# Keys and queries turned by f32r products with a unit matrix in place of fp32 transpositions

### What does this kernel compute?

```python
q = rms_norm(x @ Wq + bq, gq).reshape(b, -1, n, d)
k = rms_norm(ctx_txt @ Wk + bk, gk).reshape(b, -1, n, d)
v = (ctx_txt @ Wv + bv).reshape(b, -1, n, d)
k_img = rms_norm(ctx_img @ Wk_img + bk_img, gk_img).reshape(b, -1, n, d)
v_img = (ctx_img @ Wv_img + bv_img).reshape(b, -1, n, d)
img_x = _attend(q, k_img, v_img)
txt_x = _attend(q, k, v, k_mask)
out = (txt_x + img_x).reshape(b, -1, n * d)
return out @ Wo + bo
...
x = x + xattn(_layernorm(x), ctx_2048, ...)
x = x + ffn(_layernorm(x), ...)
```

### What does the change do?

`Qtok` and `Ktok` are declared as f32r, and a copy of the unit matrix in f32r (`idr`) is made once. The transpositions of the two become products with `idr` as the moving operand. Operations that read or write the tiles elsewhere get a cast of the view where it is needed.

```diff
--- before.py
+++ after.py
@@ -794,8 +794,9 @@
             return sctx.enter_context(nc.semaphore("s_" + n))
 
         KT, QX1, QX2 = sb("KT", [P, HP, NT * P], F32R), sb("QX1", [P, HP, SQ], F32R), sb("QX2", [P, HP, SQ], F32R)
-        Ktok = [sb(f"Ktok_{j}", [P, NT, HEADS, BLOCK]) for j in range(2)]
-        Qtok = [sb(f"Qtok_{j}", [P, QT, HEADS, BLOCK]) for j in range(2)]
+        Ktok = [sb(f"Ktok_{j}", [P, NT, HEADS, BLOCK], F32R) for j in range(2)]
+        Qtok = [sb(f"Qtok_{j}", [P, QT, HEADS, BLOCK], F32R) for j in range(2)]
+        idr = sb("idr", [P, P], F32R)
         Vx = [sb(f"Vx_{j}", [P, S, HEADS, HD + 1]) for j in range(3)]
         PT = sb("PT", [P, 8, 2, 2, SQ])
         ctxT = [sb(f"ctxT_{j}", [P, S, 2, P]) for j in range(2)]
@@ -892,14 +893,14 @@
                 def rest(b):
                     Q, K = Qtok[b % 2], Ktok[b % 2]
                     pool.wait_ge(hiq_done, b + 1)
-                    pool.tensor_scalar(Q[:, :, :, 32:48], Q[:, :, :, 0:16], 1.0, 0.0, ALU.mult, ALU.add).then_inc(qtok_done, 1)
-                    pool.tensor_tensor(Q[:, :, :, 16:32], heads(q[:]), Q[:, :, :, 0:16], ALU.subtract).then_inc(qtok_done, 1)
+                    pool.tensor_scalar(Q[:, :, :, 32:48], Q[:, :, :, 0:16].bitcast(F32), 1.0, 0.0, ALU.mult, ALU.add).then_inc(qtok_done, 1)
+                    pool.tensor_tensor(Q[:, :, :, 16:32], heads(q[:]), Q[:, :, :, 0:16].bitcast(F32), ALU.subtract).then_inc(qtok_done, 1)
                     pool.wait_ge(hik_done, b + 1)
-                    pool.tensor_scalar(K[:, :, :, 16:32], K[:, :, :, 0:16], 1.0, 0.0, ALU.mult, ALU.add).then_inc(ktok_done, 1)
-                    pool.tensor_tensor(K[:, :, :, 32:48], heads(kf[:]), K[:, :, :, 0:16], ALU.subtract).then_inc(ktok_done, 1)
+                    pool.tensor_scalar(K[:, :, :, 16:32], K[:, :, :, 0:16].bitcast(F32), 1.0, 0.0, ALU.mult, ALU.add).then_inc(ktok_done, 1)
+                    pool.tensor_tensor(K[:, :, :, 32:48], heads(kf[:]), K[:, :, :, 0:16].bitcast(F32), ALU.subtract).then_inc(ktok_done, 1)
 
                 for t in Ktok + Qtok:
-                    pool.memset(t[:, :, :, 48:64], 0.0).then_inc(zeroed, 1)
+                    pool.memset(t[:, :, :, 48:64].bitcast(F32), 0.0).then_inc(zeroed, 1)
                 for slot in range(FIRST, LAST):
                     for b, _ in due(slot + 1, "xn"):
                         norm(b)
@@ -949,8 +950,9 @@
                     for i in range(2):
                         hp = 2 * gr + i
                         for qt in range(QT):
-                            ins = pe.transpose(o[:, i * SQ + qt * P:i * SQ + (qt + 1) * P],
-                                               Qtok[b % 2][:, qt, 2 * hp:2 * hp + 2, :].rearrange("p h e -> p (h e)"), idf[:])
+                            ins = pe.matmul(o[:, i * SQ + qt * P:i * SQ + (qt + 1) * P],
+                                            Qtok[b % 2][:, qt, 2 * hp:2 * hp + 2, :].rearrange("p h e -> p (h e)"), idr[:],
+                                            start=True, stop=True)
                     ins.then_inc(filled(what, b, gr), 1)
 
                 def keys_turned(b, hp):
@@ -958,8 +960,9 @@
                         pe.wait_ge(ktok_done, 2 * b + 2)
                     o = take(pe, "kt", b, hp)
                     for k in range(NT):
-                        ins = pe.transpose(o[:, k * P:(k + 1) * P],
-                                           Ktok[b % 2][:, k, 2 * hp:2 * hp + 2, :].rearrange("p h e -> p (h e)"), idf[:])
+                        ins = pe.matmul(o[:, k * P:(k + 1) * P],
+                                        Ktok[b % 2][:, k, 2 * hp:2 * hp + 2, :].rearrange("p h e -> p (h e)"), idr[:],
+                                        start=True, stop=True)
                     ins.then_inc(filled("kt", b, hp), 1)
 
                 def rows_turned(b):
@@ -1159,6 +1162,8 @@
                 def extras():
                     dve.wait_ge(g["m_in"], 48)
                     dve.wait_ge(zeroed, 4)
+                    dve.wait_ge(g["q_in"], 48)
+                    c.did(dve.tensor_copy(idr[:], idf[:]))
                     c.link(dve.tensor_copy(lenf[:], g["len"][:]))
                     c.link(dve.tensor_scalar(mask[:], kpos[:], lenf[:, 0:1], NEG, ALU.is_ge, ALU.mult))
                     for t in Ktok:
@@ -1170,7 +1175,7 @@
                         c.did(dve.tensor_copy(t[:, :, :, HD:HD + 1], spread(spread(g["vmask"][:, 0:S], 2, HEADS), 3, 1)))
                     c.did(dve.memset(bank(O_BANK), 0.0))
                     for t in Qtok:
-                        ins = dve.memset(t[:, :, :, ONES:IMAGE], 1.0)
+                        ins = dve.memset(t[:, :, :, ONES:IMAGE].bitcast(F32), 1.0)
                     ins.then_inc(ext_done, 1)
 
                 def bias_ready():
@@ -1220,7 +1225,7 @@
                     for i in range(QT):
                         c.did(dve.scalar_tensor_tensor(q[:, i, :], q[:, i, :], rs[:, i:i + 1], g["gq"][:], ALU.mult, ALU.mult))
                     c.need(c.n)
-                    dve.tensor_copy(Qtok[b % 2][:, :, :, 0:16].bitcast(F32R), heads(q[:])).then_inc(hiq_done, 1)
+                    dve.tensor_copy(Qtok[b % 2][:, :, :, 0:16], heads(q[:])).then_inc(hiq_done, 1)
 
                 def prime_keys(b, ks):
                     for k in ks:
@@ -1229,7 +1234,7 @@
 
                 def high_keys(b):
                     c.need(c.n)
-                    dve.tensor_copy(Ktok[b % 2][:, :, :, 0:16].bitcast(F32R), heads(kf[:])).then_inc(hik_done, 1)
+                    dve.tensor_copy(Ktok[b % 2][:, :, :, 0:16], heads(kf[:])).then_inc(hik_done, 1)
 
                 def maxima(b, u):
                     n, hp, qt = 16 * b + u, u // 2, u % 2
@@ -1242,8 +1247,8 @@
                     dve.wait_ge(m_free, 16 * b + 4 * gr + 4)
                     src, rows = mx[:, :, 4 * gr:4 * gr + 4, :], Qtok[b % 2][:, :, 4 * gr:4 * gr + 4, IMAGE:S_ROWS]
                     high, low = [rows.rearrange("p t h (w j) -> p t h w j", j=2)[:, :, :, :, j] for j in range(2)]
-                    c.link(dve.tensor_copy(high.bitcast(F32R), src))
-                    dve.tensor_tensor(low, src, high, ALU.subtract).then_inc(minus_done, 1)
+                    c.link(dve.tensor_copy(high, src))
+                    dve.tensor_tensor(low, src, high.bitcast(F32), ALU.subtract).then_inc(minus_done, 1)
 
                 def divide(b, gr):
                     dve.wait_ge(ot_full, 6 * b + gr + 1)
```

### What did one profiled run look like?

How to read it: one execution, slowest core, us unless ns; L and a number is a source line. 1 busy time by engine, 2 the same in 40 slices (tenths; PEclk the granted TensorE clock), 3 DMA queues, 4 the chain that set the end, 5 groups by cost and what they waited for, 6 DMA issues and landing times.

```text
span 1036.2 us, 13171 instructions
## 1 busy us (share of the span) xinstructions
PE 898.9 (87%) x5229; PEld 581.5 (56%) x5260; DVE 565.5 (55%) x1257; ACT 317.4 (31%) x546; POOL 128.0 (12%) x113
## 2 busy tenths in 40 slices
PE   1447989897989897877398999999999999999996
PEld 1224655555555554553277756666666666666664
DVE  1267676868685868661796225353535343535333
ACT  0114656565656565653144010000000000000000
POOL 1031111202030202000551000010101010101000
PEclk9968999999999999996699999999999999999999
DMA  4300000000000000000401501212112030403001
GB/s 155 102 25 26 2 26 1 27 1 26 2 27 1 2 1 1 2 1 1 129 1 34 128 12 34 62 38 46 54 32 68 8 92 1 99 1 66 1 21 61
DMA packets 20059, 36.62 MB, mean 35 GB/s; under 512 B 3560, under 2 KB 14056, under 8 KB 18968
## 3 DMA queue, kind: packets, MB, share of 16 engines
q1 hardware_dynamic: 19848, 34.67, 12.8%
q10 hardware_dynamic: 144, 1.05, 0.3%
HBM read 32.30 MB, written 3.41 MB: 34 GB/s over the span
## 4 chain that ended last, share of the span: by engine, by line
PE 39%; DVE 10%; issue 2%; ACT 0%; DVEq 0%
PE psum L1617 11%; PE psum L1659 10%; PE psum L1608 3%; PE psum L1640 3%; PE psum L1642 3%; PE psum L1648 2%; DVE mu_w L1908 2%; PE psum L1590 2%; PE psum L1633 1%; PE psum L1575 1%; PE psum L1600 1%; DVE xhi L1828 1%; DVE x L1945 1%; DVE hh L1934 1%; PE psum L1609 1%
## 5 line engine op out<-in xcount | busy, mean ns | idle before, releaser
L1077 ACT ACTIVATE s_PT<-psum 128x1024 f32<-128x1024 f32 x128 | 131.5, 1027 | 98.5 <-PE psum L923 97.0
L1795 ACT ACTIVATE sg<-psum 128x512 f32<-128x512 f32 x32 | 19.1, 597 | 396.0 <-PE psum L1642 396.0
L1659 PE MATMUL psum<-DW,hh 128*128 128x256 f32 x512 | 121.4, 380 | 5.1 <-DVE hh L1934 3.1
L1238 DVE TENSOR_REDUCE s_mx<-psum 128x2 f32<-128x514 f32 x128 | 88.2, 689 | 52.6 <-PE psum L937 52.3
L1945 DVE SCALAR_TENSOR_TENSOR x<-psum,sums,x 128x256 f32<-128x256 f32 x128 | 56.0, 479 | 109.1 <-PE psum L1659 109.1
L1659 PEld LDWEIGHTS psum<-DW,hh 128*128 128x128 f32 x512 | 97.3, 191 | 31.8 <-issue 14.4
L937 PE MATMUL psum<-s_KT,s_QX 49*128 49x512 f32 x256 | 65.9, 512 | 39.7 <-DVE s_mx L1239 39.7
L1239 DVE TENSOR_REDUCE s_mx<-psum 128x2 f32<-128x510 f32 x128 | 86.8, 679 | 0.0
L1013 PE MATMUL psum<-s_PT,s_Vx 128*17 128x256 f32 x1280 | 85.7, 419 | 1.1 <-ACT s_PT L1077 1.1
L1920 DVE TENSOR_TENSOR aw<-psum,WB 128x512 f32<-128x512 f32 x32 | 22.1, 692 | 114.8 <-PE psum L1609 114.5
L992 PE MATMUL psum<-wkv,s_ctxT 128*128 128x512 f32 x160 | 77.8, 620 | 0.3 <-ACT s_Vx L1104 0.3
(11 more groups left out here) (193 smaller groups left out, 1440.2 us busy)
## 6 DMA issues: line engine op xcount, KB each, us to landing
WB<-w_dram SPq DMA_DIRECT2D x14, 512.0 KB
s_ctxT<-in_ctxT SPq DMA_DIRECT2D x8, 640.0 KB, 4.0
W<-in_w1T SPq DMA_DIRECT2D x8, 512.0 KB, 3.6
DW<-in_downT SPq DMA_DIRECT2D x8, 256.0 KB, 9.5
out<-x SPq DMA_DIRECT2D x4, 512.0 KB, 2.9
x<-in_x SPq DMA_DIRECT2D x1, 1792.0 KB, 10.7
wkv<-in_wkvT ACTq DMA_DIRECT2D x1, 1024.0 KB
MU<-in_muP SPq DMA_DIRECT2D x8, 128.0 KB, 4.2
```

What stands on the lines that cost most here:

```text
L1077: act.activation(PT[:, u % 8, :, :, :].rearrange("p a k n -> p (a k n)"), pair(1), ACT.Exp).then_inc(s_free, 1)
L1238: dve.tensor_reduce(mx[:, qt, 2 * hp:2 * hp + 2, 0:1], s_[:, :, 0:IMG], AX, ALU.max)
L1659: ins = pe.matmul(bank(OUT_Y)[:, (i % 2) * D:(i % 2 + 1) * D], hh[:, n % 2, k, i * P:(i + 1) * P], DW[n // NCH % 2][:, k, :], start=(k == ...
```

### How fast was the old version?

| | before |
|---|---|
| time, median of 3 (lowest to highest) | 1036.26 us (1034.49 to 1040.11) |
| profiled execution: time, span | 1037.94 us, 1036.2 us |
| TensorE products busy | 898.9 us (87%), 5229 instructions |
| TensorE weight loads busy | 581.5 us (56%) |
| VectorE busy | 565.5 us (55%) |
| ScalarE busy | 317.4 us (31%) |
| GpSimd busy | 128.0 us (12%) |

### What happened to the run time?

Slower: a run takes 2.2% more time than it did.

The change made the kernel slower: 1058.2 us against 1035.67 us (medians of four executions each), a ratio of 1.0221 (95% interval 1.0202 to 1.0240), 22.5 us more. The profiled execution has a span of 1055.8 us, 19.6 us more than before.

What follows compares the result with a forecast made beforehand. TensorE was taken to set the pace from about 71 to 453 us. Turns save 0.04 x 512 = 20 us, of which waits leave about 0.77, 16 us, giving 1020 us; range 1006 to 1066 us.

Steps and rivals of the forecast that it cites:

- TensorE sets the pace in the attention, and waits for VectorE's maxima about 30 times: From about 71 to 453 us TensorE sets the pace; 29 waits for maxima, 31.2 us, between 90 and 430 us.
- An f32r product streams 128 columns in about half of the time: In the 512 key and query turns, held likeliest: f32r streams 128 columns in about half the time.
- The weight load is as large after as before and hides behind that in part, 0.04 us saved for each of 512 turns, 20 us: In the turns, unchanged weight load partly hidden behind the stream: 0.04 x 512 = 20 us saved, about 16 reaching the end.
- If the weight load is the pace, nothing changes and the time stays at 1036 us: Rival for the turns: weight load sets the pace, time stays near 1036 us; chance of within 0.5%: 0.24.
- The strongest way to a slower time: an f32r product of 128 columns runs at the pace of a full fp32 product, 1079 us: Rival for the turns: 0.22 us each, 56 us more, waits taking some 13, about 1079 us; slower by over 0.5%: 0.34.
- The share of slots that end in a wait: In the attention, 29 of 128 slots end waiting for maxima, so about 0.77 of the 20 us reaches the end.
- The 0.89 us of four fp32 products: Time of four full fp32 products (537.59 to 538.48), 0.22 us each, the basis of the slower case.

### Why was the prediction wrong?

The main cause of the measured loss of 22 us is the clock of TensorE. A turn (one of the 512 that bring a 128x128 block of keys or queries from its tokens onto the other axis) by an f32r product streams its 128 columns for a shorter time than an fp32 transposition but follows the one ahead at the same pace as before, so the array is streaming for less of the time. The granted clock was at its half level for 94 us of the 380 us from 90 to 470 us, against 35 us before. With the products left as they are but given the unit matrix twice, so that three of four stream 256 columns, the last sequence ran at full clock again and the kernel took 1042.4 us in place of 1058.2 us.

- *TensorE sets the pace in the attention, and waits for VectorE's maxima about 30 times.* That held: 28 waits, 28.2 us, after the change. It is also why a lower clock counts nearly at its full price: 46 us more at half clock could cost 23 us, and the span grew by 19.6 us.
- *An f32r product streams 128 columns in about half of the time.* The runs bear this out, as an estimate. In the kernel with the unit matrix twice, the product of 128 columns in a group took 220 ns at the least and the median one of 256 columns 282 ns, so 128 columns are worth some 62 ns. In fp32 the median pass of 512 columns took 592 ns and the median transposition of 128 columns 273 ns, some 106 ns for 128 columns.
- *The weight load is as large after as before and hides behind that in part, 0.04 us saved for each of 512 turns, 20 us.* This is the step that failed first. The term measured zero: four turns took 0.50 and 0.44 us, before 0.49 and 0.44 us. The load did not stay as large: it went from 141 to 192 ns, and it took over the pace that the stream had set. Two runs speak for this: with twice the columns to stream the groups took only 0.02 to 0.03 us longer, so the stream does not set their pace, and f32r transpositions, whose load takes 142 ns, needed 0.37 and 0.34 us for four. The Trainium skill, "TensorE: Matmul & The Clock Gate", section "LDWEIGHTS (loading the stationary operand)", puts the load at its columns divided by 1.2, an estimated 107 ns for 128 columns. The trace's pace of 0.11 us for a product is near that estimate; the records of the loads (141 and 192 ns) are above it and the 0.085 us of an f32r transposition is below it, and the measurement decides.
- *If the weight load is the pace, nothing changes and the time stays at 1036 us.* This is where the forecast missed the side. The sum had no term for the clock: what does not set the pace was taken to cost nothing. With less streamed at the same pace the granted clock fell: in the last sequence the same four slots of the pipeline, with waits for the maxima at the same places, took 13.7 us in place of 10.0 us, the forty value products in them 4.43 us in place of 2.35 us.
- *The strongest way to a slower time: an f32r product of 128 columns runs at the pace of a full fp32 product, 1079 us.* The side was right and the mechanism not: four turns would have taken 0.89 us and took 0.44 to 0.50 us. So it is luck that 1058 us lies within the stated 1006 to 1066 us: no mechanism that was named gives it.

Two readings in the sums were a little off and decide nothing. The share of slots that end in a wait set 29 waits, counted from 90 to 430 us, against all 128 slots; in that stretch there are 110, so the share is 0.26 and the forecast would have been 1021 us. The 0.89 us of four fp32 products runs from weight load to weight load; from product to product, as the turns were read, it is 1.00 us (the next product starts at 538.59 us).

Other causes were tried. With the tiles in f32r and the copy of the unit matrix, but fp32 transpositions, the kernel took 1038.1 us, a ratio of 1.0012 (0.9990 to 1.0035). The longer weight load alone is not the loss, since the kernel with 256 columns has it too (189 ns). That any shift in time would have restored the clock is excluded by a product of 16 columns ahead of each group, which lengthened a group by 0.01 to 0.07 us and left 1059.9 us. With the queries alone turned by f32r products the kernel took 1045.5 us, half of the loss.

Whether a turn is a transposition or a product is not by itself what decides the clock. In the stretch from 430 to 470 us the granted clock was 0.99 with fp32 transpositions, 0.64 with f32r products of 128 columns, 1.00 with f32r products most of which stream 256 columns, and 0.84 with f32r transpositions (the slowest execution of ten). The Trainium skill, "TensorE: Matmul & The Clock Gate", section "Part 4: PE-mode transpose", holds that a transposition does not count as busy for the clock in the way a product does. By that rule, products in place of transpositions would have held the clock up and given back some of the 35 us at half clock. The traces show the contrary, 0.64 in place of 0.99, and the measurement decides. The kernel with f32r transpositions took 1040.8 us, a ratio of 1.0031 (0.9999 to 1.0064): by an estimate, a gain in pace (four turns in 0.34 to 0.37 us) and a loss in clock (0.928 to 0.947 over ten whole executions, 0.941 to 0.964 in 13 of the kernel before) that about cancel.

Two things stay open. That it is the shorter streaming, and nothing else that came with the 256 columns, that moved the clock is the reading that is left, not one shown by itself; one shift in time was tried, not every one. And the kernel with 256 columns is still 7 us slower than the one before. In its profiled execution 4.6 us were left: 1.1 us up to the end of the attention, and 3.5 us in the mixture of experts, which the change does not touch and where the granted clock from 900 us to the end was 0.97 in place of 1.00. Whether that is so in its other executions is not known.

### What carries over to other kernels?

Before a product on TensorE is made quicker, ask what sets its pace, the stream or the weight load. Where the load does, a shorter stream saves nothing, and here it went with a lower clock. Read the granted clock of each stretch beside the busy share, above all where the engine already waits every few microseconds for another one: here, with waits at the same places, the last sequence ran at 0.99 or at 0.64 of the full clock. A turn that streams a needless second half can be quicker than one that doesn't: 1042.4 us against 1058.2 us for the whole kernel. And compare single traces with care: with fp32 transpositions two executions had 0.95 and 0.92 in the long stretch, at nearly the same time (spans of 1036.2 and 1036.8 us).

### What did the runs show of the hardware that was not expected?

- The weight load of a 128x128 block took 140 to 142 ns in the median in front of a transposition, fp32 or f32r, and 189 to 192 ns in front of an f32r product of the same block.
- Four f32r transpositions of 128x128 took 0.34 to 0.37 us from start to start, four fp32 transpositions or f32r products 0.44 to 0.50 us.
- At the half clock four turns took 0.91 us from start to start as fp32 transpositions (102.56 to 103.47 us) and 0.92 us as f32r products (102.72 to 103.64 us), about twice their time at the full clock: the two kinds cost the same at either level. Four f32r transpositions took 0.55 us there (102.50 to 103.05 us).
